# A mixture-of-experts block on one core: another order in the head, weights asked for on ScalarE's queue, and the last roots on GpSimd

## What was changed

The first half of the shared weights is asked for by ScalarE's queue instead of SyncE's, which now loads the four blocks of x first. ScalarE normalises block 0 before it rounds the weights, loads the table for silu with a small activation of its own, and has another order. VectorE normalises block 0 before it takes the statistics of block 1, and has the first two products of the hidden chunks at other places. The first chunk is multiplied as its parts arrive. `rstd` of blocks 2 and 3 comes from GpSimd: an integer first guess and three Newton steps. There are 10 instead of 30 warming matmuls behind the first turning.

```diff
 # SyncE
-            load_x(0)
-            load_x(1)
-            load_shared(0)
-            for g in range(2, B):
+            for g in range(B):
                 load_x(g)
...
 # GpSimd
+            def rstd_of(gs):
+
+                ts = slice(TG * gs[0], TG * (gs[-1] + 1))
+                pool.wait_ge(ve_ready, pass_of[gs[0]] + 1)
+                after(G.tensor_copy(guess[:, :, ts], ve[:, :, ts].bitcast(I32)))
+                after(G.tensor_scalar(guess[:, :, ts], guess[:, :, ts], -0.5, float(0x5F3759DF), ALU.mult, ALU.add))
+                after(G.tensor_copy(guess_i[:, :, ts], guess[:, :, ts]))
+                y = guess_i[:, :, ts].bitcast(F32)
+                for step in range(3):
+                    after(G.tensor_tensor(nw_a[:, :, ts], y, y, ALU.mult))
+                    after(G.tensor_tensor(nw_b[:, :, ts], nw_a[:, :, ts], ve[:, :, ts], ALU.mult))
+                    after(G.tensor_scalar(nw_c[:, :, ts], nw_b[:, :, ts], -0.5, 1.5, ALU.mult, ALU.add))
+                    if step < 2:
+                        after(G.tensor_tensor(guess[:, :, ts], y, nw_c[:, :, ts], ALU.mult))
+                        y = guess[:, :, ts]
+                    else:
+                        G.tensor_tensor(rstd[:, :, ts], y, nw_c[:, :, ts], ALU.mult).then_inc(rstd_ready, 1)
+
+            split_shared(0)
+            split_shared(1)
+            pool.wait_ge(U_hi_s, 1)
+            for j in range(3):
+                last = G.tensor_tensor(U_lo[:, j, :], U_raw[:, :], U_hi[:, j, :].bitcast(F32), ALU.subtract)
+            last.then_inc(U_ready, 1)
+            rstd_of(PASSES[2])
+            split_shared(2)
+            split_shared(3)
...
 # ScalarE
+            act.dma_start(sw_raw[:, 0, 0:IS // 2], sg_in[:, 0:IS // 2]).then_inc(sw_loaded[0], 16)
+            act.dma_start(sw_raw[:, 1, 0:IS // 2], su_in[:, 0:IS // 2]).then_inc(sw_loaded[0], 16)
             root_of(PASSES[0])
+            normalize(0)
             round_shared(0)
-            normalize(0)
+            turned_hi(0)
+            round_shared(1)
             root_of(PASSES[1])
-            turned_hi(0)
-            normalize(1)
-
-            act.wait_ge(rwT_turned, 1)
-            act.wait_ge(rwT_zeroed, 1)
-            C.copy(rwT[:, B - 1, 0:E], rw_ps).then_inc(rwT_hi_s, 1)
-            round_shared(1)
-            turned_hi(1)
-            root_of(PASSES[2])
-            silu_chunk(0)
-            normalize(2)
-            normalize(3)
-            silu_chunk(1)
-
             act.wait_ge(U_loaded, 16)
             for j in range(3):
                 last = C.copy(U_hi[:, j, :], U_raw[:, :])
             last.then_inc(U_hi_s, 1)
+            act.wait_ge(fill_zeroed, 1)
+            C.activation(first_silu[:, :], fill[:, 0:1], ACT.Silu)
+            silu_chunk(0)
+            normalize(1)
+            act.wait_ge(rwT_turned, 1)
+            act.wait_ge(rwT_zeroed, 1)
+            C.copy(rwT[:, B - 1, 0:E], rw_ps).then_inc(rwT_hi_s, 1)
+            silu_chunk(1)
+            turned_hi(1)
+            normalize(2)
+            normalize(3)
             turned_hi(2)
             turned_hi(3)
             silu_chunk(2)
...
 # VectorE
             stats_of(0)
             variances_of(PASSES[0])
-            stats_of(1)
             rstd_of(PASSES[0])
             normalize(0)
+            stats_of(1)
             variances_of(PASSES[1])
+            turned_lo(0)
+            rstd_of(PASSES[1])
+            normalize(1)
             stats_of(2)
-            rstd_of(PASSES[1])
-            turned_lo(0)
-            normalize(1)
             stats_of(3)
+            variances_of(PASSES[2])
+            mult_chunk(0)
...
             turned_lo(1)
+            mult_chunk(1)
             rstd_of(PASSES[2])
             normalize(2)
-            mult_chunk(0)
             normalize(3)
...
-            mult_chunk(1)
...
 # TensorE
+            def first_chunk():
+
+                w_hi, w_lo = sw_hi[:, :, 0:P], sw_lo[:, :, 0:P]
+                m_hi, m_lo = xnT_hi[:, 0:S], xnT_lo[:, 0:S]
+                gate, up = gate_b[0][:, :], up_bank(0)[:, :]
+                pe.wait_ge(sw_hi_s, 1)
+                pe.wait_ge(xnT_hi_s, 1)
+                M(gate, w_hi[:, 0, :], m_hi, start=True, stop=False)
+                M(up, w_hi[:, 1, :], m_hi, start=True, stop=False)
+                pe.wait_ge(xnT_ready, 1)
+                M(gate, w_hi[:, 0, :], m_lo, start=False, stop=False)
+                M(up, w_hi[:, 1, :], m_lo, start=False, stop=False)
+                pe.wait_ge(sw_ready, 1)
+                M(gate, w_lo[:, 0, :], m_hi, start=False, stop=True).then_inc(gate_done, 1)
+                M(up, w_lo[:, 1, :], m_hi, start=False, stop=True).then_inc(chunk_done, 1)
...
-            warm(WARMING // 2)
-            up_of_block(0, 0)
+            warm(10)
+            first_chunk()
+            up_of_block(0, 1)
             turn(1)
-            up_of_block(0, 1)
+            up_of_block(0, 2)
             pe.wait_ge(rwT_ready, 1)
             logits(0)
             logits(1)
-            up_of_block(0, 2)
             turn(2)
             turn(3)
             up_of_block(0, 3)
```

More of the change, by code:

```diff
@@ L158, in moe_attention_kernel @@
         nw_c = sb("nw_c", [P, 2, NT])
+        first_silu = sb("first_silu", [P, 1])
+        guess = sb("guess", [P, 2, NT])
+        guess_i = sb("guess_i", [P, 2, NT], I32)
         rstd = sb("rstd", [P, 2, NT])
@@ L331, in _ @@
             sp.dma_start(U_raw[:, :], U_in).then_inc(U_loaded, 16)
-            load_shared(1)
+            sp.dma_start(sw_raw[:, 0, IS // 2:IS], sg_in[:, IS // 2:IS]).then_inc(sw_loaded[1], 16)
+            sp.dma_start(sw_raw[:, 1, IS // 2:IS], su_in[:, IS // 2:IS]).then_inc(sw_loaded[1], 16)
             sp.wait_ge(fill_set, 1)
@@ L417, in _, with split_shared @@
             G.iota(row2[:, :, 1].bitcast(I32), pattern=[[P, NT]], base=T, channel_multiplier=1)
-            for i in range(CS // 2):
+            def split_shared(i):
                 cols = slice(2 * P * i, 2 * P * (i + 1))
@@ L572, in round_shared @@
                 C.copy(sw_hi[:, :, cols], sw_raw[:, :, cols]).then_inc(sw_hi_s, 1)
+            act.dma_start(sw_raw[:, 0, 0:IS // 2], sg_in[:, 0:IS // 2]).then_inc(sw_loaded[0], 16)
+            act.dma_start(sw_raw[:, 1, 0:IS // 2], su_in[:, 0:IS // 2]).then_inc(sw_loaded[0], 16)
             root_of(PASSES[0])
+            normalize(0)
             round_shared(0)
-            normalize(0)
+            turned_hi(0)
+            round_shared(1)
             root_of(PASSES[1])
-            turned_hi(0)
+            act.wait_ge(U_loaded, 16)
+            for j in range(3):
+                last = C.copy(U_hi[:, j, :], U_raw[:, :])
+            last.then_inc(U_hi_s, 1)
+            act.wait_ge(fill_zeroed, 1)
+            C.activation(first_silu[:, :], fill[:, 0:1], ACT.Silu)
+            silu_chunk(0)
             normalize(1)
@@ L708, in rstd_of @@
                 n = pass_of[gs[0]] + 1
[L709 to L714, removed]
+                if gs != PASSES[2]:
+                    dve.wait_ge(root_ready, n)
+                    then(V.reciprocal(nw_a[:, :, ts], root[:, :, ts]))
+                    then(V.tensor_tensor(nw_b[:, :, ts], nw_a[:, :, ts], ve[:, :, ts], ALU.mult))
+                    then(V.scalar_tensor_tensor(out=nw_c[:, :, ts], in0=nw_b[:, :, ts], scalar=0.25,
+                                                in1=root[:, :, ts], op0=ALU.mult, op1=ALU.add))
+                    V.reciprocal(rstd[:, :, ts], nw_c[:, :, ts]).then_inc(rstd_ready, 1)
                 dve.wait_ge(rstd_ready, n)
@@ L914, in _ @@
                             ).then_inc(rwT_ready, 1)
-            variances_of(PASSES[2])
             dve.wait_ge(consts, 1)
```

## The computation

```
xn     = layernorm(x)                                  # eps 1e-5
y      = xn @ U                                        # 128 -> 32
attn   = softmax(-(|y_i|^2 + |y_j|^2 - 2 y_i.y_j)) @ xn
r      = xn * rsqrt(mean(xn*xn) + eps)
probs  = softmax(r @ router_w.T)                       # 8 experts, best 2 of each token
routed = experts' silu(xg @ rg) * (xg @ ru) @ rd       # 320 slots each, weighted, added back
shared = silu(xn @ sg) * (xn @ su) @ sd                # inner width 1024
out    = x + attn + shared + routed
```

## Baseline

| what | before |
|---|---|
| median of 3 runs | 215.22 us (215.12 to 216.39) |
| profiled execution | 212.24 us |
| its span | 210.5 us |
| busy TensorE, VectorE, ScalarE, GpSimd | 163.4, 120.1, 103.7, 82.2 us |
| TensorE busy in 10 to 20, 20 to 30, 30 to 43 us | 9.21, 9.93, 13.00 us |
| TensorE busy in 60 to 70, 70 to 80, 80 to 90 us | 1.94, 2.32, 2.31 us |

### Its profile

How to read it: one execution, slowest core, us unless ns; L and a number is a source line. 1 busy time by engine, 2 the same in 40 slices (tenths; PEclk the granted TensorE clock), 3 DMA queues, 4 the chain that set the end, 5 groups by cost and what they waited for, 6 DMA issues and landing times.

```text
span 210.5 us, 3180 instructions
## 1 busy us (share of the span) xinstructions
PE 163.4 (78%) x1003; PEld 141.8 (67%) x1003; DVE 120.1 (57%) x295; ACT 103.7 (49%) x220; POOL 82.2 (39%) x92
## 2 busy tenths in 40 slices
PE   6789999999400610399999999999988979999900
PEld 6667569779100500398888889988978869978900
DVE  5998689883001000248977767666666467744065
ACT  2479889195300000536757565677768576633000
POOL 4222300077777775000000000066997894755000
PEclk9999999999855555589999999999999999999985
DMA  6999689011111000000546300002525601010694
GB/s 185 314 147 229 181 246 341 16 51 55 51 51 43 8 0 0 0 0 0 153 149 160 100 3 0 0 5 81 186 67 172 187 30 33 28 34 28 178 291 139
DMA packets 29119, 20.73 MB, mean 99 GB/s; under 512 B 2253, under 2 KB 25832, under 8 KB 29104
## 3 DMA queue, kind: packets, MB, share of 16 engines
q1 hardware_dynamic: 25200, 16.84, 29.8%
q0 software_dynamic: 1792, 2.65, 4.0%
q10 hardware_dynamic: 2112, 1.05, 1.9%
HBM read 12.36 MB, written 7.92 MB: 96 GB/s over the span
## 4 chain that ended last, share of the span: by engine, by line
PE 58%; another core or an unknown queue 17%; DVE 8%; DMA 6%; ACT 4%; issue 4%; POOLq 1%; ACTq 0%; DVEq 0%; POOL 0%
PE bank L1011 11%; PE bank L1013 11%; PE bank L1012 11%; PE bank L1174 4%; PE bank L1176 4%; PE bank L1175 4%; DMA row<-routed_dram 4%; PE bank L1129 3%; PE bank L1087 3%; PE bank L1190 2%; PE bank L1060 1%; DMA acc<-in_L_attn_x_dram 1%; PE bank L1201 1%; DVE stats L692 1%
## 5 line engine op out<-in xcount | busy, mean ns | idle before, releaser
L532 ACT ACTIVATE silu<-bank 128x512 f32<-128x512 f32 (+1 forms) x64 | 33.4, 521 | 35.4 <-PE bank L1013 34.9
L438 POOL DMA_INDIRECT slots_dram<-row,slot_i x32 | 31.3, 978 | 27.5 <-issue 27.5
L1087 PE MATMUL bank<-row,hid_s 128*128 128x129 f32 x128 | 19.6, 312 | 27.4 <-DVE acc L832 23.0
L843 DVE TENSOR_TENSOR bank<-bank,silu 128x320 f32<-128x320 f32 (+1 forms) x48 | 27.1, 565 | 23.4 <-ACT silu L532 12.2
L1087 PEld LDWEIGHTS bank<-row,hid_s 128*128 128x128 f32 x128 | 18.4, 225 | 30.1 <-issue 16.0
L444 POOL TENSOR_TENSOR ew_lo<-sw_raw,ew_hi 128x1024 fp32r<-128x1024 f32 x5 | 12.0, 2403 | 58.0 <-ACT ew_hi L554 57.3
L1011 PE MATMUL bank<-xnT_hi,sw_hi 128*128 128x512 f32 x64 | 26.4, 412 | 0.8 <-ACT silu L532 0.5
L457 POOL DMA_INDIRECT routed_dram<-eo,xg x24 | 23.0, 958 | 9.1 <-issue 7.2
L849 DVE TENSOR_TENSOR hid_lo<-bank,hid_hi 128x320 fp32r<-128x320 f32 (+1 forms) x48 | 26.3, 548 | 0.0
L524 ACT ACTIVATE hid_s<-bank 128x512 f32<-128x512 f32 x16 | 8.4, 596 | 34.4 <-remote 33.2
L1013 PE MATMUL bank<-xnT_hi,sw_lo 128*128 128x512 f32 x64 | 25.2, 393 | 0.0
(11 more groups left out here) (148 smaller groups left out, 312.0 us busy)
## 6 DMA issues: line engine op xcount, KB each, us to landing
sw_raw<-in_L_ffn_rg_dram SPq DMA_DIRECT2D x8, 256.0 KB
sw_raw<-in_L_ffn_ru_dram SPq DMA_DIRECT2D x8, 256.0 KB
rd_raw<-in_L_ffn_rd_dram SPq DMA_DIRECT2D x8, 256.0 KB
routed_dram<-fill SPq DMA_DIRECT2D x1, 2048.0 KB, 11.8
slots_dram<-fill SPq DMA_DIRECT2D x1, 1300.0 KB, 12.4
xg<-slots_dram SPq DMA_DIRECT2D x8, 130.0 KB, 2.3
acc<-in_L_attn_x_dram SPq DMA_DIRECT2D x4, 256.0 KB, 3.8
row<-row SPq DMA_DIRECT2D x1, 1024.0 KB, 5.6
```

What stands on the lines that cost most here:

```text
L438: G.indirect_dma_start(slots_dram, bass.IndirectOffsetOnAxis(slot_i[:, k, t:t + 1], 0), row[:, t, 0:RW], None, bounds_check=E * CAP - 1, o ...
L532: C.activation(silu[:, q % 2, 0:n], gate_b[q % 2][:, 0:n], ACT.Silu).then_inc(silu_ready, 1)
L843: V.tensor_tensor(hid, up[:, 0:n], silu[:, q % 2, 0:n], ALU.mult).then_inc(hid_ready, 1)
L1087: last = M(down_b[h][:, (D + 1) * (i % 2):(D + 1) * (i % 2 + 1)], probs[:, b % 2, j, P * i:P * i + P], xn_ones[:, TG * b + j, :], start=(j ...
```

## On the chip

Run time went up by 2.2%.

| what | before | after |
|---|---|---|
| median | 215.48 us (213.31 to 216.85, 10 runs) | 219.91 us (218.78 to 220.78, 10 runs) |
| profiled execution | 212.24 us | 218.34 us |
| its span | 210.5 us | 216.5 us |

The ratio is 1.0221, with a 95% interval of 1.0177 to 1.0266: the kernel became slower by 4.4 us. Where the runs of a kernel fall into a quick and a slow state, the ratios here set quick runs against quick ones (12 of the 27 runs of the kernel before that stand beside the first four experiments, with a median of 214.49 us), while medians and ranges are of all runs.

A forecast was written before the change was run, and what follows sets the result against it. TensorE was taken to bound the head from its first product, with routing and GpSimd's scatter following its order. Later turnings (+1.5 us) and 0.2 for the silu and product ahead gave 216.9 us, range 213.6 to 219.0.

The forecast's parts named there:

- The front of the head gets shorter: first product at 9.3 us: TensorE's first product starts at about 9.3 instead of 11.18 us, allowing half a microsecond for block 0 landing beside the weights.
- The variances of blocks 2 and 3 come at 14.4: Ready at about 14.4 instead of 13.48 us, since their statistics now stand behind the whole of block 1.
- GpSimd's fifteen steps take 3.5 us, by 0.24 each: Roots of blocks 2 and 3: fifteen dependent steps on GpSimd take 3.5 us, where before they took 2.3.
- Turnings over at 20.2: Turnings of blocks 2 and 3 end at about 20.2 instead of 18.71 us; TensorE idles over a microsecond before them.
- The forecast's four terms: Turnings' end: variances at about 14.4, roots 3.5 us, normalising 1.64 us, last turning about half a microsecond.
- A later routing moves the end by as much: Behind the head: other engines crawl until the scatter is over, so routing's delay reaches the end in full; sum +1.5 us.
- 0.2 us for the silu and product ahead: Blocks 2 and 3: silu and product now ahead of them on ScalarE and VectorE add 0.2 us.
- Not slower if GpSimd's steps take 0.15 us: Strongest way to be not slower: GpSimd's steps take 0.15 us, turnings end where they did, time 215.1 us.

The follow-up runs named there:

- the first four experiments: Kernel after with weights back on SyncE's queue, 219.70 us; one Newton step, 218.54; both edits, 217.22; kernel before with GpSimd's roots alone, 217.68.
- both at once: Kernel after with the weights back on SyncE's queue and one Newton step instead of three on GpSimd: 217.22 us, ratio 1.0173.

## Looking back

### Why the prediction was wrong

The prediction was 216.9 us, slower by 1.7, in a range of 213.6 to 219.0; 219.91 was measured, slower by 4.4. The direction and the mechanism (blocks 2 and 3 come later, and nothing behind returns it) were right. What failed are two terms of the sum, both too small: how much later the variances of blocks 2 and 3 come, 0.9 us forecast and 2.04 measured, and how long GpSimd takes over their roots, 3.5 us forecast and 4.38 measured. The likeliest outcome by its chances was a time within 1%, with 0.47, which missed as well.

The main cause of the measured outcome: blocks 2 and 3 are normalised and turned (transposed by TensorE) 3.81 us later (the turnings end at 22.52 instead of 18.71 us), and everything behind, bound by TensorE and then by GpSimd's scatter, keeps that. The first scatter starts 3.95 us later. With one Newton step instead of three on GpSimd and the weights back on SyncE's queue the turnings ended at 19.61, the scatter began at 42.66 instead of 45.56 and the kernel took 217.22 us. GpSimd's longer root is the largest part: with one Newton step alone the turnings came 1.67 us earlier, with the weights back alone 0.61.

- **The front of the head gets shorter: first product at 9.3 us.** It came at 10.10, ahead of 11.18 as forecast, but by 1.1 instead of 1.9 us. Half a microsecond had been allowed for block 0 landing beside the weights; it was 1.23 us (statistics at 4.77 instead of 3.54). With the queue changed alone in the kernel before it was 1.31 us. The Trainium skill, "DMA: Bandwidth & Descriptors", section "Queues, rings and completion order", says that ScalarE's and SyncE's queues own rings on the same 16 DMA engines, which take turns between them. The traces agree: 512 KB asked for on the second queue were in the way of the first 256 KB.
- **The variances of blocks 2 and 3 come at 14.4.** They came at 15.52, and this term was mis-sized: 2.04 us later than before instead of 0.9. With the weights back on SyncE's queue and one Newton step they came at 14.30, so 1.22 of it goes with the landing (with the weights back alone it was 0.63). The order, which puts the statistics behind the whole of block 1, has the rest, and in it VectorE operations that took 1.05 and 0.60 us where they take 0.17 otherwise, while GpSimd subtracted for the low parts of the weights from 9.15 to 11.84. The Trainium skill, "SBUF — State Buffer", section "SBUF: two separate sides", says that VectorE and GpSimd share a pair of ports under an exclusive lock, which one holds for a whole instruction. The trace agrees: GpSimd's subtractions took 1.27 to 1.30 us each, so by an estimate from these rows the first ended at about 10.43 and the second at 11.84, and the two slow operations of VectorE ended at 10.44 and 11.85. The kernel before has such an operation too, of 1.09 us, so it is no new cost in itself.
- **GpSimd's fifteen steps take 3.5 us, by 0.24 each.** They took 4.31 (15.59 to 19.90), 0.29 each. The 0.24 came from three subtractions that didn't depend on each other; in the chain each step also waits 0.07 us for the release. With its start the root took 4.38 us instead of 2.02; moved to GpSimd alone in the kernel before it took 4.39. Eight steps fewer brought 1/std 2.34 us and the turnings 1.67 us forward.
- **Turnings over at 20.2.** They were over at 22.52. (The forecast's four terms add up to 20.0.) The two late terms add up to 2.04 + 2.36 = 4.40 us; 0.6 of that vanished, because before TensorE was still busy with a chunk when blocks 2 and 3 were ready, and now it waits 2.6 us for them. The way of adding was right, the terms were too small.
- **A later routing moves the end by as much.** This held up to the end of the attention products: 3.81 at the turnings, 3.95 at the first scatter, which runs for 40.7 us in both kernels, 4.13 at that end. The medians differ by 4.4. Behind the attention the trace after took another 1.9 us more (117.6 against 115.7 to its end); the six traces of the experiments took 116.3 to 119.2 there, and why isn't known.
- **0.2 us for the silu and product ahead.** Not seen as such: ScalarE had been idle for 4.88 us when it could normalise blocks 2 and 3. But with one Newton step on GpSimd, VectorE took 1/std up 0.73 us late, behind the product of chunk 1, so the cost lay hidden behind GpSimd's longer root.
- **Not slower if GpSimd's steps take 0.15 us.** They took 0.29, about twice that. Even with the root as long as before and block 0 landing as early, the turnings ended 0.90 us late.

Open remains how much of the time the order costs by itself. The turnings say 0.9 us; the kernel with the weights back and one Newton step took 0.7 to 3.7 us longer than the kernel before, by which runs of that one it is set against. Also, the parts don't add: in the kernel before, GpSimd's roots alone moved the turnings by 3.1 us and the queue alone by 3.0, each with TensorE's clock down for a while (0.56 and 0.80 in stretches of their traces), and the whole change by 3.8.

### What to carry to other kernels

Price a chain of small dependent operations by the release between two steps as well as by the work, from a chain of the profile and not from a row of independent ones; an engine that is idle isn't a free one when its fifteen steps lie on the path. What is needed first should have the transfers to itself: another queue had the first weights there at about 6.1 instead of 6.7 us, and held up the block on which everything waited by 1.2 us. A product that starts earlier is worth nothing if the engine then stands before the next stage; follow the gain to the next wait.

### What the runs showed of the hardware

TensorE's clock fell in one kernel and not in another behind nearly the same wait: 2.60 us of idling before the turnings were followed by a granted clock of 0.59 in 23 to 26 us with the weights back on SyncE's queue, 2.58 us by 1.00 in the kernel after. Ahead of the wait TensorE had done the same seven products in both. With the clock at 0.50 products started 0.43 instead of 0.23 us apart; from the turnings to the scatter it took 1.56 us longer there, which ate the whole gain of the earlier landing. Why the clock fell in one and not in the other stays open.

Behind the scatter the last 48 attention products took 7.12, 7.27, 8.14 and 8.20 us in four traces (before, after, one Newton step, both at once), so a gain in the head can also be lost there. They begin at a granted clock of 0.50, the lower level, in all four, and the time goes with how long that lasts: before, they began at 87.69 and the clock was 1.00 from 91 us on; with both at once they began at 88.80 and it was 0.50 up to 94 us. Why the other engines crawl while GpSimd scatters stays open.
